# A mixture-of-experts stage rebuilt on packed rows, read and written by offset

**Trace summary.** The page is one execution under the profiler, slowest core; times in us unless marked ns, Lnnn a source line. Parts: engine busy times, 40 slices in busy tenths (PEclk is TensorE's granted clock), DMA queues, the critical chain, the costliest instruction groups (busy, mean ns, idle before and its releaser), DMA issues. The chain is left out here.

```text
span 1308.1 us, 24673 instructions
## 1 busy us (share of the span) xinstructions
PE 1220.0 (93%) x7168; PEld 1055.2 (81%) x7168; DVE 954.8 (73%) x2018; ACT 701.2 (54%) x1860; POOL 642.5 (49%) x664
## 2 busy tenths in 40 slices
PE   6888879999999999999999999999995999999995
PEld 5767767888888878888878888888884788888885
DVE  3857647767777767677767677677773699999997
ACT  3003236666656756666656666666661555555552
POOL 0600045555666655565746665565542344555452
PEclk9868979999999999999999999999996899999998
DMA  9300011020010121111121020011012011111100
GB/s 280 101 1 1 1 49 23 20 65 26 18 55 20 26 60 26 25 50 25 21 65 25 18 58 18 25 25 25 17 26 81 27 49 48 48 48 48 38 10 33
DMA packets 37039, 53.23 MB, mean 41 GB/s; under 512 B 12368, under 2 KB 21392, under 8 KB 35888
## 3 DMA queue, kind: packets, MB, share of 16 engines
q1 hardware_dynamic: 36912, 51.75, 14.5%
HBM read 50.55 MB, written 1.18 MB: 40 GB/s over the span
## 5 line engine op out<-in xcount | busy, mean ns | idle before, releaser
L936 ACT ACTIVATE a_probs<-ps,a_nbias 128x128 f32<-128x128 f32 (+7 forms) x256 | 192.7, 753 | 156.2 <-DVE a_nbias L1052 155.5
L1064 DVE TENSOR_TENSOR a_pT_l<-ps,a_pT_h 128x512 fp32r<-128x512 f32 x288 | 185.0, 684 | 92.4 <-ACT a_pT_h L946 92.3
L1052 DVE CUSTOM_DVE_ANT_0 ps<-ps,a_mask,a_nqrs 128x128 f32<-128x128 f32 (+7 forms) x256 | 206.6, 821 | 62.6 <-issue 38.4
L805 POOL TENSOR_TENSOR a_qsum<-a_qrot 128x512 f32<-128x512 f32 x64 | 82.3, 1285 | 233.0 <-DVE a_qrot L699 233.0
L946 ACT ACTIVATE a_pT_h<-ps 128x512 fp32r<-128x512 f32 x288 | 159.7, 619 | 11.2 <-PE ps L1214 10.4
L1214 PE MATMUL ps<-ident,a_probs 128*128 128x128 f32 x1152 | 154.9, 274 | 4.8 <-DVE a_pT_l L1064 3.8
L1392 POOL TENSOR_TENSOR m_act_l<-m_act_f,m_act_h 128x512 fp32r<-128x512 f32 x64 | 82.7, 1293 | 150.1 <-ACT m_act_h L1450 150.1
L50 PE MATMUL ps<-a_kT_h,a_qT_h 128*128 128x512 f32 (+3 forms) x384 | 133.5, 348 | 13.0 <-DVE a_qT_l L1039 3.9
L1214 PEld LDWEIGHTS ps<-ident,a_probs 128*128 128x128 f32 x1152 | 130.3, 140 | 18.0 <-DVE a_pT_l L1064 8.0
L51 PE MATMUL ps<-a_kT_l,a_qT_h 128*128 128x512 f32 (+3 forms) x384 | 134.3, 350 | 0.0
L52 PE MATMUL ps<-a_kT_h,a_qT_l 128*128 128x512 f32 (+3 forms) x384 | 133.9, 349 | 0.0
(11 more groups left out here) (206 smaller groups left out, 3231.7 us busy)
## 6 DMA issues: line engine op xcount, KB each, us to landing
a_recip<-recip_rows SPq DMA_DIRECT2D x64, 256.0 KB, 3.6
m_raw<-in_m_w SPq DMA_DIRECT2D x32, 385.0 KB, 3.0
a_wset<-in_a_wset SPq DMA_DIRECT2D x8, 1024.0 KB, 6.0
r_xT<-in_xT SPq DMA_DIRECT2D x1, 1024.0 KB, 5.7
x_tok<-in_x SPq DMA_DIRECT2D x1, 1024.0 KB, 9.4
f_quant<-in_f_up_q SPq DMA_DIRECT2D x1, 1024.0 KB, 11.8
f_scale<-in_f_up_scale SPq DMA_DIRECT2D x2, 512.0 KB, 11.7
f_quant<-in_f_down_q SPq DMA_DIRECT2D x1, 1024.0 KB, 14.3
```

The lines of the kernel that those rows point to most:

```text
L936: act.activation(probs[:, s % 2, h, 0:L], score_bank(s, h), ACT.Exp, scale=-1.0, bias=nbias[:, s % 2, h:h + 1], accum_out=total[:, s % 2, ...
L1052: dve.tensor_tensor_reduce(out=score_bank(s, hh), in0=score_bank(s, hh), in1=mask[:, S - L:S], scale=nqrs[:, s % 2, hh:hh + 1], scalar=-MA ...
L1064: dve.tensor_tensor(pT_l[:, u % FBUF, :], turn_bank(("p", s, kt)), pT_h[:, u % FBUF, :].bitcast(F32), ALU.subtract).then_inc(pT_lo, 1)
```

**Timings so far.**

| | before |
|---|---|
| median of 3 runs | 1309.61 us (1308.72 to 1310.66) |
| profiled execution | 1309.91 us, span 1308.1 us |
| TensorE matmul busy | 1220.0 us (93%) |
| VectorE busy | 954.8 us (73%) |
| ScalarE / GpSimd busy | 701.2 / 642.5 us |
| DMA | 53.23 MB, mean 41 GB/s |
| instructions | 24673 |

**Computes.**

```python
B, S, H, E, K, I = (2, 256, 256, 32, 4, 128)   # S*B is 1,024 rows here
logits = x @ gate_w.T + gate_b
topk_logits, topk_idx = jax.lax.top_k(logits, K)
topk_weight = jax.nn.softmax(topk_logits.astype(jnp.float32), axis=-1)
flat_idx = topk_idx.reshape(-1)
xs = jnp.repeat(x, K, axis=0)
order = jnp.argsort(flat_idx)
xt = xs[order]
gid = flat_idx[order]
group_sizes = jnp.bincount(flat_idx, length=E).astype(jnp.int32)
gate = jax.lax.ragged_dot(xt, w_gate, group_sizes) + b_gate[gid]
up = jax.lax.ragged_dot(xt, w_up, group_sizes) + b_up[gid]
gate = jnp.minimum(gate, SWIGLU_LIMIT)
up = jnp.clip(up, -SWIGLU_LIMIT, SWIGLU_LIMIT)
glu = gate * jax.nn.sigmoid(SWIGLU_ALPHA * gate)
activated = (up + 1.0) * glu
outs = jax.lax.ragged_dot(activated, w_down, group_sizes) + b_down[gid]
outs = outs[jnp.argsort(order)].reshape(-1, K, H)
y = jnp.sum(outs * topk_weight[..., None], axis=1)
x = _layernorm(x + y, axis=-1)
```

**Patch.** The stage sorts instead. From the top 4 of each token it counts the tokens of each expert, ranks every (token, expert) pair, and finds for each of the 4,096 packed rows its token (`ids`). The normalised rows are stored to DRAM (`x_rows`), read back packed by 32 indirect DMAs of 128 rows from GpSimd, and transposed into `xsT`. Then come 63 steps of 128 packed rows at an offset held in a register, each for one expert also held in a register: 4 gate/up products and one down product, in plain fp32 with no high and low parts. Gate/up weights (256 KB) come by one DMA for each step, up to 28 ahead; the down weights of all experts are resident. The results of a step are stored to DRAM (`y_rows`); when all are there, 32 indirect DMAs read them back by token, and VectorE adds them with their coefficients. The stage's code is unrolled where before it looped over groups of 4 experts. The attention stage's closing transposes and high/low split go away, and its layernorm moves into the new stage, behind clears of used semaphores by SyncE.

```diff
@@ -235,11 +240,11 @@
                                  in1=self.piece(n, self.scale), op0=ALU.add, op1=ALU.mult).then_inc(self.w_scaled, 1)
 
 
-def retention_stage(nc, ps, x_tok, xT_h, xT_l, ident, ffn, operands, d):
...
+        x_rows = nc.dram_tensor("x_rows", (S, D), F32).ap()
+        y_rows = nc.dram_tensor("y_rows", (WINDOWS * P, D), F32).ap()
...
-        clip_done = sem("clip_done")
-        down_mm, y_done, stored = sem("down_mm"), sem("y_done"), sem("stored")
+        count, cum, first = sb("count", [P, NE]), sb("cum", [P, NE]), sb("first", [P, NE])
...
+            for semaphore in spent:
+                sp.sem_clear(semaphore)
             sp.dma_start(gate_w[:], d["m_gate_w"].rearrange("(k p) n -> p k n", p=P)).then_inc(gate_loaded, 16)
             sp.dma_start(gate_b[:], d["m_gate_b"].broadcast_to([P, NE])).then_inc(gate_loaded, 16)
-            for e in range(EPB):
-                sp.dma_start(raw[:, e, :], d["m_w"][e]).then_inc(w_loaded[e], 16)
-            sp.dma_start(b_down[:], d["m_b_down"]).then_inc(down_loaded, 16)
-            with sp.Fori(1, NE // EPB) as i:
-                for j in range(EPB):
-                    sp.wait_ge(w_lo, EPB * i + j - EPB + 1)
-                    sp.dma_start(raw[:, j, :], d["m_w"][EPB * i + j]).then_inc(w_loaded[j], 16)
+            sp.dma_start(before[:], d["c_before"].rearrange("p (a n) -> p a n", a=2)).then_inc(route_loaded, 16)
+            sp.dma_start(table[:], d["c_route"]).then_inc(route_loaded, 16)
+            sp.dma_start(b_gate[:], d["m_b_gate"]).then_inc(bias_loaded, 16)
+            sp.dma_start(b_up[:], d["m_b_up"]).then_inc(bias_loaded, 16)
+            sp.dma_start(b_down[:], d["m_b_down"]).then_inc(bias_loaded, 16)
+            sp.dma_start(w_down[:], d["m_w_down"]).then_inc(down_loaded, 16)
+
+            def load_weights(k):
+                e = sp.value_load(where[k:k + 1, 1:2], min_val=0, max_val=NE - 1)
+                sp.dma_start(w_gu[:, k % NW, :], d["m_w_gu"][bass.ds(e, 1)].rearrange("o p c -> (o p) c"))\
+                  .then_inc(gu_loaded[k % NW], 16)
+
+            sp.wait_ge(where_done, 3)
+            for k in range(NW):
+                load_weights(k)
+            for k in range(WINDOWS + 2):
+                if k + NW < WINDOWS:
+                    sp.wait_ge(gu_mm, k + 1)
+                    load_weights(k + NW)
+                if k >= 2:
+                    n = k - 2
+                    sp.wait_ge(y_done, n + 1)
+                    sp.dma_start(y_rows[n * P:(n + 1) * P, :], yb[:, n % NY, :]).then_inc(y_stored[n % NY], 16)
...
+            norm_in.pool(pool)
+            pool.memset(ones[:], 1.0).then_inc(r_ready, 1)
+            pool.memset(xsT[:, :, ROWS:ROWS + P], 0.0).then_inc(tail_zero, 1)
+            pool.wait_ge(route_loaded, 16 * 2)
+            pool.tensor_copy(before_r[:], before[:, 0, :]).then_inc(r_ready, 1)
+            pool.tensor_copy(every_r[:], before[:, 1, :]).then_inc(r_ready, 1)
+            pool.wait_ge(x_stored, 16 * NT)
+            pool.wait_ge(ids_done, 1)
+            for i in range(TILES):
+                if i >= NX:
+                    pool.wait_ge(xs_tr, i - NX + 1)
+                pool.indirect_dma_start(xg[:, i % NX, :], None, x_rows, bass.IndirectOffsetOnAxis(ids[:, i:i + 1], 0))\
+                    .then_inc(xg_loaded[i % NX], 16)
+            pool.wait_ge(wrow_done, 1)
+            for j in range(NY):
+                pool.wait_ge(y_stored[j], 16 * len(range(j, WINDOWS, NY)))
+            for t in range(NT):
+                for k in range(TOPK):
+                    n = t * TOPK + k
+                    if n >= NG:
+                        pool.wait_ge(sum_done, n - NG + 1)
+                    pool.indirect_dma_start(yg[:, n % NG, :], None, y_rows,
+                                            bass.IndirectOffsetOnAxis(wrow[:, t, k:k + 1], 0))\
+                        .then_inc(yg_loaded[n % NG], 16)
             norm.pool(pool)
...
+                act.dma_start(x_rows[t * P:(t + 1) * P, :], xa[:, t, :]).then_inc(x_stored, 16)
+                act.wait_ge(x_tr, t + 1)
+                act.activation(xT[:, :, t * P:(t + 1) * P], x_bank(t).rearrange("p (k q) -> p k q", k=KD), ACT.Copy)\
+                   .then_inc(xT_done, 1)
+            act.wait_ge(nbest_done, 1)
+            act.wait_ge(logit_done, NT)
+            for t in range(NT):
+                act.activation(expo[:, t, :], logit[:, t, 0:NE], ACT.Exp, bias=nbest[:, t:t + 1]).then_inc(exp_done, 1)
+            act.wait_ge(mine_tr, 1)
+            act.activation(mineT[:], ps[0:NE, 4, 0:P], ACT.Copy).then_inc(mineT_done, 1)
+
+            def rows_transposed(i):
+                act.wait_ge(xs_tr, i + 1)
+                act.activation(xsT[:, :, i * P:(i + 1) * P], xs_bank(i).rearrange("p (k q) -> p k q", k=KD), ACT.Copy)\
+                   .then_inc(xsT_done, 1)
+
+            def gelu(k):
+                act.wait_ge(gate_done, k + 1)
+                if k >= 2:
+                    act.wait_ge(act_done, k - 1)
+                act.activation(glu[:, k % 2, :], gate[:, k % 2, :], ACT.Gelu_apprx_sigmoid).then_inc(glu_done, 1)
+
+            def results(k):
+                act.wait_ge(down_mm, k + 1)
+                if k >= NY:
+                    act.wait_ge(y_stored[k % NY], 16 * (k // NY))
+                act.activation(yb[:, k % NY, :], y_bank(k), ACT.Copy).then_inc(y_done, 1)
+
+            rows_transposed(0)
+            for k in range(WINDOWS + 2):
+                if k + 1 < TILES:
+                    rows_transposed(k + 1)
+                if k < WINDOWS:
+                    gelu(k)
+                if k >= 2:
+                    results(k - 2)
             for th in range(NHALF):
                 act.wait_ge(coefT_mm, th + 1)
                 act.activation(coefT[:, th * HALF:(th + 1) * HALF], ps[0:NE, 6 + th, :], ACT.Copy)\
                    .then_inc(coefT_done, 1)
...
-                cols = slice(th * HALF, (th + 1) * HALF)
-                dve.tensor_tensor(xT[:, :, cols], xT_h[:, :, cols].bitcast(F32), xT_l[:, :, cols].bitcast(F32),
-                                  ALU.add).then_inc(x_joined, 1)
+            norm_in.dve_moments(dve)
+            dve.wait_ge(norm_in.s_rstd, 3)
+            for t in range(NT):
+                dve.tensor_scalar(xa[:, t, :], x_tok[:, t, :], norm_in.mv[:, t, 0:1], norm_in.rstd[:, t:t + 1],
+                                  ALU.subtract, ALU.mult).then_inc(norm_in.s_x, 1)
             dve.wait_ge(gate_loaded, 16 * 2)
...
-            dve.reciprocal(rsum[:], esum[:]).then_inc(rsum_done, 1)
-            dve.wait_ge(rsum_done, 1)
+            dve.tensor_tensor(sel[:], marked[:, :, 0:NE], logit[:, :, 0:NE], ALU.not_equal).then_inc(sel_done, 1)
+            dve.wait_ge(count_mm, 1)
+            dve.tensor_copy(count[:], ps[:, 6, 0:NE]).then_inc(count_done, 1)
+            dve.wait_ge(count_done, 1)
+            dve.wait_ge(r_ready, 1)
+            dve.tensor_tensor_scan(cum[:], ones[:], count[:], 0.0, ALU.mult, ALU.add).then_inc(first_chain, 1)
+            dve.wait_ge(first_chain, 1)
+            dve.tensor_tensor(first[:], cum[:], count[:], ALU.subtract).then_inc(first_chain, 1)
+            dve.wait_ge(first_chain, 2)
+            dve.wait_ge(rank_mm, 1)
+            rank = ps[:, 7, 0:NT * NE].rearrange("p (t e) -> p t e", t=NT)
+            dve.tensor_tensor(place[:], rank, wide(first[:], NT), ALU.add).then_inc(key_chain, 1)
+            dve.wait_ge(key_chain, 1)
+            dve.scalar_tensor_tensor(out=key[:], in0=place[:], scalar=1.0, in1=chosen, op0=ALU.add, op1=ALU.mult)\
+               .then_inc(key_chain, 1)
+            dve.wait_ge(key_chain, 2)
...
-                    dve.tensor_scalar(up[:, m % 2, :], up[:, m % 2, :], LIMIT, -LIMIT, ALU.min, ALU.max)\
-                       .then_inc(clip_done, 1)
-                    dve.wait_ge(clip_done, n + 1)
-                    dve.wait_ge(glu_done, n + 1)
-                    if not first or m >= 2:
-                        dve.wait_ge(act_lo, n - 1)
-                    dve.scalar_tensor_tensor(out=act_f[:, m % 2, :], in0=up[:, m % 2, :], scalar=1.0,
-                                             in1=glu[:, m % 2, :], op0=ALU.add, op1=ALU.mult).then_inc(act_done, 1)
-                    if first and m == 0:
-                        add_biases()
-                    if first and m == LATER:
...
-
...
+            row_matches(0)
+            pairs = "p t k -> p (t k)"
+            dve.tensor_tensor(is_tile[:].rearrange("p t k i -> p (t k) i"), wide(iota[:, 0:TILES], NT * TOPK),
+                              high[:].rearrange(pairs).rearrange("p (n o) -> p n o", o=1)
+                              .broadcast_to([P, NT * TOPK, TILES]), ALU.is_equal).then_inc(id_chain, 1)
+            dve.wait_ge(id_chain, 1)
+            dve.tensor_tensor(id_tile[:].rearrange("p t k i -> p t (k i)"), is_tile[:].rearrange("p t k i -> p t (k i)"),
```

(212 more changed lines are left out.)

302 lines of the change are left out of this document (163 added, 139 removed).

**Outcome.** Change in run time: -6.2%.

The changed kernel takes 1228.4 us (median of 4, 1226.07 to 1230.34) against 1310.09 us for the kernel before: a ratio of 0.9377, 95% interval 0.9359 to 0.9396. That is 81.7 us less. The forecast was 1262 us, from a step of 2.6 us that turned out to be 2.07 us.

A forecast was written before the change was run, and what follows sets the result against it. TensorE was taken to bound the old 304 us stage; the new serial pieces sum to 45 + 164 + 3 + 42 + 3 = 257 us, 47 us less. Predicted 1262 us, range 1215 to 1315 us.

The forecast's parts named there:

- a step of 2.6 us: Each of the 63 serial steps: fp32 products 2.2 us, with transposes and register loads about 2.6 us, 164 us together.
- TensorE bounds the stage, and VectorE hides behind it: Old stage, 304 us: 64 units of 24 matmuls fill it, with VectorE's 0.74 us evictions hidden behind them.
- Routing 45 us: Start of the new stage: logits, VectorE steps, row matches, fp32 products, gate weights, DRAM round trip and first packed rows, 45 us.
- the last store 3 us: After the 63 steps: the last store of results lands in DRAM after 3 us.
- reading back 42 us: After the last store: 32 indirect reads issued serially by GpSimd, at an estimated 1.3 us each, 42 us.
- closing 3 us: End of the new stage: closing sums and biases before the final norm, 3 us.
- transposes and register loads: Part of each step beyond its products, which give 2.2 us; with it a step is about 2.6 us.
- The feared slow ending: Register loads and engine crossings hold a step at 3.3 us, an indirect read takes 2 us: 1329 us; slower 0.13.
- the queues can carry the transfers meanwhile: During the 63 steps: weights, reads and stores, some 29 MB, which the queues can carry alongside.

**Why the forecast had the direction and most of the sum right, and the step wrong.**

**The main cause of the gain is the number of row tiles.** The old stage put all 1,024 tokens through all 32 experts: 256 tiles of 128 rows, in 64 units of four. In its trace VectorE's 64 activation products (first and last start at the end of the row) stand 4.23 us apart:

```profile
L1529 DVE SCALAR_TENSOR_TENSOR m_act_f<-m_up,m_glu x64: 691/693/1829, 1024.7 to 1291.1; 128x512 f32<-128x512 f32 x64
```

Packed rows need 63 tiles. With only 8 of the 32 experts' units left in the old kernel (64 tiles, and the weight loads and splits of 8 experts) the kernel took 1103.6 us, 204.5 us less than before. The real change keeps 81.7 of these. The rest went, by the traces of that run and of the changed kernel, from layernorm scale to layernorm scale of the stage:

- The 8-expert run's stage takes 100.6 us, about 67.7 of it in its 16 units (16 x 4.23) and 32.9 at its two ends.
- The changed kernel's 63 steps take 130.3 us, 62.6 us more than those 16 units. A packed tile costs 2.07 us where an old one cost 4.23 / 4 = 1.06 us.
- Routing, the trip of the rows through DRAM, and reading the results back with their sums take 41.9 + 3.3 + 41.5 + 3.8 = 90.5 us, 57.6 us more than the old stage's two ends.
- 100.6 + 62.6 + 57.6 = 220.8 us, the changed stage. The two differences are taken from the traces, so the sum closes by itself; what was tested is the 204.5 us.

**That cheaper work in each tile is the reason was tried and fell.** A packed tile is dearer than an old one, not cheaper. And in the old kernel, one fp32r matmul in place of three changed nothing (1310.57 against 1311.16 us); without VectorE's clip and with all three matmuls it changed nothing either (1309.93 against 1312.56 us); both together gave 15.9 us. The changed stage also splits nothing in high and low parts, and what that saves by itself was not measured; packing with the old three matmuls for each product was not run either.

**"TensorE bounds the stage, and VectorE hides behind it": half right.** TensorE was 100% busy and its relief was needed: with VectorE down to 73% the time stood still. But with a third of the matmuls the time stood still as well, VectorE at 94%. A second limit of nearly the same length lay behind TensorE: VectorE's own sequence of work. Of 100 us of the old kernel it was busy for 93.8 us and waited 5.6 us, for its own clip. With one matmul for three and the clip taken out it was busy for 80.9 us and waited 19.8 us ahead of the activations' product, for ScalarE's GELU by the order of the program, so the unit fell only to 4.0 us. That last step is read from the trace and not isolated by a run. The forecast did not need this step for its sum, because packing cuts the work of every engine.

**Routing 45 us, the last store 3 us, reading back 42 us, closing 3 us: close.** Routing, counted like the forecast from the end of the opening layernorm scale, measured 39.3 us, the others 3.3, 41.5 and 3.8 us. The reading back rested on 1.3 us for an indirect read, a guess that no row of the old kernel backed; that it came near is luck in part. GpSimd issues one in 1.25 us. With plain loads from SyncE in their place the kernel took 1210.5 us, 17.9 us less, and in the changed kernel GpSimd issues its reads one behind the other with nothing to wait for. So it is the issue by GpSimd and not the landing (2.7 us, overlapped) or VectorE's 0.48 us sums that sets this piece. The Trainium skill, on the page DMA: Bandwidth & Descriptors, section SWDGE vs HWDGE vs iDMA, says that for DMAs issued from GpSimd software computes the descriptors, and that the path of the other issuing engines emits them in hardware, with a faster setup. The traces agree as far as the times go: 0.95 us busy and 0.30 us between for each indirect read, against 0.43 us for a plain one issued by SyncE.

**The step: 2.6 us forecast, 2.07 us measured, 34 us in all, of the 39 us by which the stage was forecast too long (257 against 218.2 us).** The kernel as a whole came out 34 us under the forecast. That TensorE's stream sets the step was right; the size was not, nor was adding the register loads to the matmuls. The forecast took 0.6 us for an fp32 product of 256 columns from eight products in the old kernel between 1022 and 1028 us. There the granted clock was 0.67 on average, so some of them ran at the lower of the two levels. From the third step on the clock is 1.00 and such a product takes 0.44 us; one of 128 columns takes 0.22 us where 0.4 was assumed. TensorE's array needs 1.33 us for the five products of a step, not 2.2, and 1.55 us with the transposes of the first 32 steps. Against that, two register loads at 0.48 us each were hidden in a lump of "transposes and register loads". They count for more than was thought: with the offsets loaded once the kernel took 1203.2 us, 25.2 us less, and a late step fell from 1.94 to 1.33 us. With gate and up computed twice, 0.89 us more work in the array, the kernel took only 16.8 us more, at 2.22 us for a late step. So a step is the longer of two parallel streams, the array's matmuls and the sequencer's issue and loads, where the forecast had added them up.

**The feared slow ending did not come.** It wanted 3.3 us for a step and 2 us for an indirect read. No crossing between engines shows in the steps: of 21.8 us of TensorE's waits there, 21.4 are its own issue, and only 0.4 us one on VectorE. That the queues can carry the transfers meanwhile, 28 MB between 1030 and 1170 us where 29 were forecast, was nearly right. The DMA engines were over 90% busy in the first 60 us of the steps, and two waits of ScalarE for a store of results, 2.6 us together, stretched one step to 3.15 us. With the offsets loaded once such a wait came to 5.1 us and held TensorE for 5.5 us, so the transfers lie close behind the register loads there.

**What to carry to other kernels.**

Before pricing a cheaper instruction, ask what else would hold the loop at the same length: here two limits within a few per cent of each other made each single relief worthless and both together worth 16 us, and only fewer passes through the loop paid. Take a duration for a new loop from rows at the clock which that loop will have, and keep the sequencer's work (register loads, address operations) apart from the array's: the two overlap, and the longer one is the step. Count what a gather adds at both ends as serial time: it was 58 of the 204 us that the smaller number of tiles was worth.

**What the runs showed of the hardware.**

- A load of one offset from SBUF into a register of TensorE's sequencer takes 0.31 us, with 0.17 us of register operations and a bounds check behind it, while issued matmuls go on. When the array has 1.33 us of work in a step and two such loads, a late step is 1.94 us; with 2.22 us of array work the loads are free.
- In the old loop VectorE's clip of 128 x 512 in SBUF takes 0.41 us alone, and up to 2.1 us beside GpSimd. The old kernel's timeline:

```profile
1142.99 0.41 DVE L1523 TENSOR_SCALAR m_up<-m_up 128x512 f32<-128x512 f32 x1
...
1145.34 1.29 POOL L1392 TENSOR_TENSOR m_act_l<-m_act_f,m_act_h 128x512 fp32r<-128x512 f32 x1 [2.39 <-ACT m_act_h L1450]
...
1146.59 1.85 POOL L1385 TENSOR_TENSOR m_w_l<-m_raw,m_w_h 128x768 fp32r<-128x768 f32 x1
1146.81 1.91 DVE L1523 TENSOR_SCALAR m_up<-m_up 128x512 f32<-128x512 f32 x1
```

  The second clip begins as GpSimd's second subtraction has just begun, and both end within 0.3 us of each other. The Trainium skill, on the page SBUF — State Buffer, section SBUF: two separate sides, calls the port pair that the two engines share an exclusive lock, which one of them, VectorE for certain operations only, holds for a whole instruction while the other is fully blocked. The trace agrees: 1.63 us were left of GpSimd's instruction when the clip began, and 1.63 + 0.41 = 2.04 us is near the 1.91 us measured. With one matmul for three and the clip taken out as well, the next VectorE instruction with operands in SBUF stretched more beside GpSimd, from 0.83 to 0.99 us on average. That gave back 0.16 us for each unit.
- The routing's 64 short fp32 matmul instructions ran at a granted clock of 0.50, the lower level, after TensorE had been idle for 8.8 of the 20 us before them, and took 14 us.
